# Both layer norms' subtract-and-scale on GpSimd, and attention units without a register loop

### What does this kernel compute?

```python
def _layernorm(x, axis=-1, eps=1e-05):
    m = jnp.mean(x, axis=axis, keepdims=True)
    v = jnp.var(x, axis=axis, keepdims=True)
    return (x - m) / jnp.sqrt(v + eps)

x = x + tanh(g_xattn[0]) * xattn(_layernorm(x), ctx, itok, 0, Wq, Wk, Wv, Wo, bo)
x = x + tanh(g_ffn[0]) * ffn(_layernorm(x), router_weight, router_bias, w_gate, w_up, w_down)

# xattn: softmax over masked scores, per head
scores = jnp.where(mask, NEG, jnp.einsum('bhqd,bhkd->bhqk', q, k))
attn = jnp.einsum('bhqk,bhkd->bhqd', softmax(scores / sqrt(HD)), v)
# ffn: every expert e is computed for every token, weighted by the router's combine
out = out + combine[:, e:e + 1] * (silu(xf @ w_gate[e].T) * (xf @ w_up[e].T) @ w_down[e].T)
```

### Which lines change?

The subtract-and-scale of both norms is issued on GpSimd, at the start of its step and right behind the power; VectorE no longer has them. VectorE waits for the second norm of the unit before ahead of overwriting its mean and variance. Every engine's steps are written out, without the register loop over steps 3 to 5.

```diff
-LOOP_FROM, LOOP_TO = 3, NU - 2
...
-        def pipeline(eng, step):
-            for u in range(-1, LOOP_FROM):
-                step(u)
-            with eng.Fori(LOOP_FROM, LOOP_TO) as u:
-                step(u)
-            for u in range(LOOP_TO, NU + 3):
+        def pipeline(step):
+            for u in range(-1, NU + 3):
                 step(u)
...
+            def normalise1(u):
+
+                pool.wait_ge(rstd1_ready, min(u + 2, len(X_CHUNKS)))
+                if past(u, 0):
+                    pool.wait_ge(xk_done, u + 1)
+                for j in range(2):
+                    col = bass.ds(2 * u + 2 + j, 1)
+                    last = nc.gpsimd.tensor_scalar(xh[:, j, :], tile_of(x_all, u + 1, j), mv1[:, col, 0], rstd1[:, col],
+                                                   ALU.subtract, ALU.mult)
+                last.then_inc(xh_ready, 1)
+
+            def normalise2(u):
+
+                pool.wait_ge(rstd2_ready, u - 1)
+                if live(u, -3):
+                    pool.wait_ge(x2_turned, u - 2)
+                for j in range(2):
+                    last = nc.gpsimd.tensor_scalar(xh2[:, j, :], tile_of(x1_all, u - 2, j), mv2[:, j, 0:1],
+                                                   rstd2[:, j:j + 1], ALU.subtract, ALU.mult)
+                last.then_inc(xh2_ready, 1)
+
             def step(u):
+                if live(u, 1):
+                    normalise1(u)
                 if live(u, -2):
                     pool.wait_ge(var2_ready, u - 1)
                     nc.gpsimd.tensor_tensor(rstd2[:, :], var2[:, :], minus_half[:, 0:2], ALU.pow).then_inc(rstd2_ready, 1)
+                    normalise2(u)
...
-            def layernorm2(u):
-
-                dve.wait_ge(rstd2_ready, u - 1)
-                if live(u, -3):
-                    dve.wait_ge(x2_turned, u - 2)
-                for j in range(2):
-                    last = nc.vector.tensor_scalar(xh2[:, j, :], tile_of(x1_all, u - 2, j), mv2[:, j, 0:1],
-                                                   rstd2[:, j:j + 1], ALU.subtract, ALU.mult)
-                last.then_inc(xh2_ready, 1)
-
             def step(u):
-                if live(u, 1):
-                    if isinstance(u, int) and u < LOOP_FROM:
-                        dve.wait_ge(rstd1_ready, min(u + 2, len(X_CHUNKS)))
-                    if past(u, 0):
-                        dve.wait_ge(xk_done, u + 1)
-                    for j in range(2):
-                        col = bass.ds(2 * u + 2 + j, 1)
-                        last = nc.vector.tensor_scalar(xh[:, j, :], tile_of(x_all, u + 1, j), mv1[:, col, 0], rstd1[:, col],
-                                                       ALU.subtract, ALU.mult)
-                    last.then_inc(xh_ready, 1)
...
                 if live(u, -2):
+                    if live(u, -3):
+                        dve.wait_ge(xh2_ready, u - 2)
                     for j in range(2):
                         last = nc.vector.bn_aggr(mv2[:, j, :], stats2[:, j, :])
...
-                if live(u, -2) and not step_is(u, NU):
-                    layernorm2(u)
...
                     silu_times_up(0, 1)
-                    layernorm2(u)
                     weighted(0, 0)
```

More of the change, by code:

```diff
@@ L327, in step @@
                     sp.dma_start(wd_f[:, :, :], a["wdT"].rearrange("(q p) d -> p q d", p=P)).then_inc(ld_wd, 16)
-            pipeline(sp, step)
+            pipeline(step)
             with sp.Fori(0, NG - 1) as g:
@@ L481, in yT_out @@
                 nc.scalar.copy(yT[:, :], ps_yT[:, :]).then_inc(yT_ready, 1)
-            pipeline(act, step)
+            pipeline(step)
             silu(0, FILL)
@@ L605, in _ @@
             pool.wait_ge(ld_tables, 16)
-            pipeline(pool, step)
+            pipeline(step)
             for q in range(FILL - 1, EP):
@@ L973, in step @@
                     last.then_inc(st2_ready, 1)
-                if step_is(u, LOOP_FROM - 1):
-                    dve.wait_ge(rstd1_ready, len(X_CHUNKS))
                 if step_is(u, NU - 2) or step_is(u, NU - 1):
@@ L979, in step @@
                     routing(route1, 4)
-            pipeline(dve, step)
+            pipeline(step)
             def group(g, last):
@@ L1310, in _ @@
             pe.wait_ge(ld_wk, 16)
-            pipeline(pe, step)
+            pipeline(step)
             for q in range(FILL, EP):
```

### What does the profiler show before the change?

The page is one execution under the profiler, slowest core; times in us unless marked ns, Lnnn a source line. Parts: engine busy times, 40 slices in busy tenths (PEclk is TensorE's granted clock), DMA queues, the critical chain, the costliest instruction groups (busy, mean ns, idle before and its releaser), DMA issues. The chain is left out here.

```text
span 211.6 us, 4505 instructions
## 1 busy us (share of the span) xinstructions
PE 177.5 (84%) x1392; PEld 126.6 (60%) x1392; DVE 180.0 (85%) x479; ACT 110.5 (52%) x227; POOL 103.5 (49%) x92
## 2 busy tenths in 40 slices
PE   0577979759879799797968896799998999999993
PEld 0224556537547466564746665686785888678871
DVE  1878999999797987979989899999999999965752
ACT  2115667536457374675646744278542754465451
POOL 5653839477452445454721106627452745376550
PEclk9999999999999999999999999699999999999999
DMA  4897010100000100000000000000001000100101
GB/s 109 239 360 266 25 29 25 29 25 0 28 25 2 47 0 25 25 6 25 3 0 3 0 2 5 0 0 0 0 2 50 0 0 0 50 0 0 53 0 50
DMA packets 9055, 7.96 MB, mean 38 GB/s; under 512 B 592, under 2 KB 8528, under 8 KB 9040
## 3 DMA queue, kind: packets, MB, share of 16 engines
q1 hardware_dynamic: 8608, 7.45, 11.2%
q10 hardware_dynamic: 432, 0.33, 0.8%
HBM read 6.72 MB, written 1.05 MB: 37 GB/s over the span
## 5 line engine op out<-in xcount | busy, mean ns | idle before, releaser
L546 POOL TENSOR_TENSOR hid_lo<-hid,hid_hi 128x512 fp32r<-128x512 f32 x31 | 40.2, 1299 | 42.4 <-ACT hid_hi L475 42.4
L553 POOL TENSOR_TENSOR k_exp<-kT,tables 128x1024 f32<-128x1024 f32 x15 | 30.1, 2007 | 30.7 <-DVE kT L899 20.1
L1037 PE MATMUL ps_scores<-k_exp,q_blk 128*128 128x512 f32 x64 | 34.2, 616 | 0.0
L352 ACT ACTIVATE probs<-s_sub 128x512 f32<-128x512 f32 x32 | 20.2, 631 | 19.3 <-DVE s_sub L663 19.2
L475 ACT CAST hid_hi<-hid 128x512 fp32r<-128x512 f32 x32 | 19.7, 617 | 16.8 <-DVE hid L824 16.8
L467 ACT ACTIVATE silu_g<-ps_scores 128x512 f32<-128x512 f32 x32 | 19.0, 597 | 15.1 <-PE ps_scores L1067 14.6
L815 DVE TENSOR_TENSOR gu<-silu_g,ps_scores 128x512 f32<-128x512 f32 x32 | 21.8, 681 | 4.7 <-PE ps_scores L1067 4.6
L824 DVE TENSOR_TENSOR hid<-gu,ps_pT 128x512 f32<-128x512 f32 x32 | 21.7, 681 | 2.9 <-PE ps_pT L1093 2.1
L663 DVE TENSOR_TENSOR s_sub<-ps_scores,s_max 128x512 f32<-128x512 f32 x32 | 22.0, 689 | 1.8 <-DVE s_max L654 0.6
L654 DVE TENSOR_REDUCE s_max<-ps_scores 128x8 f32<-128x512 f32 x32 | 21.9, 683 | 1.9 <-PE ps_scores L1037 1.8
L1019 PEld LDWEIGHTS ps_pT<-tables,probs 128*128 128x128 f32 x128 | 15.2, 142 | 8.6 <-issue 7.4
(11 more groups left out here) (137 smaller groups left out, 390.6 us busy)
## 6 DMA issues: line engine op xcount, KB each, us to landing
ctx_k<-in_ctxT SPq DMA_DIRECT2D x8, 128.0 KB, 2.4
ctx_v<-in_ctxT SPq DMA_DIRECT2D x8, 128.0 KB, 2.3
keys_tok<-in_itok SPq DMA_DIRECT2D x1, 896.0 KB, 9.2
out_x<-y_out SPq DMA_DIRECT2D x3, 256.0 KB, 2.3
wg_f<-in_wgT SPq DMA_DIRECT2D x1, 512.0 KB, 5.2
wu_f<-in_wuT SPq DMA_DIRECT2D x1, 512.0 KB, 6.0
expert_rows_f<-in_c_expert_rows SPq DMA_DIRECT2D x1, 512.0 KB, 6.7
wd_f<-in_wdT SPq DMA_DIRECT2D x1, 512.0 KB, 7.7
```

Of the source, the lines that this page charges most:

```text
L352: nc.scalar.activation(probs[:, j, 512 * b:512 * b + 512], flat(s_sub[:, j, HH * b:HH * b + HH, :]), ACT.Exp, scale=SM_SCALE).then_inc(pro ...
L546: nc.gpsimd.tensor_tensor(hid_lo[:, q % RING, :], hid[:, q % 2, :], hid_hi[:, q % RING, :].bitcast(F32), ALU.subtract).then_inc(hid_lo_rea ...
L553: nc.gpsimd.tensor_tensor(k_exp[:, j, :, :, :], kT[:, j, :, :].unsqueeze(2).broadcast_to([P, 2, HH, S]), head_mask[:, :].unsqueeze(1).unsq ...
L1037: nc.tensor.matmul(ps[j][:, b, :], q_blk[:, j, b, :], flat(k_exp[:, j, b, :, :]), start=False, stop=True).then_inc(scores_done, 1)
```

### What were the times without the change?

| | value |
|---|---|
| time, median of 3 runs | 214.32 us (213.63 to 214.56) |
| span of the profiled execution | 211.6 us |
| busy TensorE, VectorE | 177.5 us (84%), 180.0 us (85%) |
| busy ScalarE, GpSimd | 110.5 us (52%), 103.5 us (49%) |

### What was predicted before the run?

VectorE was taken to bound the kernel in the attention units. Savings of 9 us from five units and 2 us from unstretched instructions, less 1 us back, made 10 us: 204.5 us, between 199 and 210.5.

### What happened to the run time?

The edit saved 5.5% of the run time.

The kernel after takes 202.42 us (median of 4 runs, 202.31 to 202.64), the kernel before beside it 213.97 us. The ratio is 0.9448, with a 95% interval from 0.9411 to 0.9484; the medians lie 11.5 us apart. The profiled span falls from 211.6 to 200.8 us.

What follows compares the result with a forecast made beforehand.

Steps and rivals of the forecast that it cites:

- VectorE as the bound of the attention units, with five stretched second norms: Attention units: VectorE bounds the kernel; GpSimd's key expansion stretches some five second-norm pairs, each holding VectorE for 2.24 us.
- That VectorE ran almost without a gap: Attention units: VectorE's one regular pause is 1.12 us, before the masked keys, in a period of 12.93 us.
- the excess in the 13.9 us of all second norms: Second norm's 16 instructions on VectorE: 5.4 us of 13.9 us if unstretched, so 8.5 us excess, some five stretched pairs.
- The term of 1.8 us for each of five units, 9 us: Attention units: TensorE's 1.48 us wait for o_tok goes and some later VectorE work moves up, saving 1.8 us each.
- Counting the unrolling as nothing: Register loop: writing its steps out was taken to change the time by nothing.
- The 2 us from unstretched instructions, mostly where VectorE also carries the routing: Unstretched norm instructions taken off VectorE: perhaps 2 us more saved, mostly where VectorE also carries the routing.
- GpSimd's price of 0.35 to 0.65 us per instruction: GpSimd, four norm instructions per unit: each costs a quarter to half of 1299 ns, with 2 us free before the expansion.
- The 1 us back, for a first norm that comes late on GpSimd: First norm, now behind GpSimd's last work of the unit before: TensorE may wait for it, losing 1 us.

### Why was the prediction right, and which steps were not?

The main cause of the measured 11.5 us: VectorE's subtract-and-scale was held up by GpSimd instructions that ran beside it, and the change made that impossible by putting both on GpSimd. In the middle units the second norm's pair of instructions took 2.24 us beside a 1.90 us expansion of the keys, and 0.60 us when it was merely moved ahead of the expansion on VectorE. That move alone, with VectorE's work and the register loop unchanged, brought the kernel from 214.45 to 206.68 us. It also took the pair's plain 0.6 us out from between the masked keys and TensorE's wait, but a middle unit became 1.51 us shorter, more than that can explain. Beyond the loop written out, the second norm is worth 8.6 us of the gain; the first norm adds 1.7 us, and there the hold-up is argued from rows only; the written-out loop gives the rest.

- **VectorE as the bound of the attention units, with five stretched second norms, was right for the middle units.** A unit took 12.93 us, of which TensorE waited 1.48 us for VectorE. With the loop written out a unit takes 12.45 us with the second norm on VectorE and 11.24 us with it on GpSimd, 212.74 and 204.11 us for the kernel. That VectorE ran almost without a gap said too much: it was busy for 10.92 of the 12.93 us, and beside its pause of 1.12 us it had two of 0.22 us and one of 0.19 us. A sixth stretched pair, the last, of 1.62 us, was not counted: a pair that nothing holds up is busy for 0.58 to 0.60 us, so the excess in the 13.9 us of all second norms is 9.2 us, where the prediction had 8.5 us.
- **The term of 1.8 us for each of five units, 9 us, came near in its sum but not in its parts.** With the loop written out, the second norm alone on GpSimd gave 8.6 us. A middle unit became only 1.2 us shorter by it (12.45 to 11.24 us), because TensorE then limits the unit: its matmuls are busy for 11.13 us of it. The period from masked keys to masked keys that holds the first slow second norm became 2.4 us shorter (13.97 to 11.58 us), and the last pair, which was not counted, gave some 1.4 us where it stood (3.66 to 2.30 us between VectorE's steps for the experts before it and behind it). That these errors nearly cancelled is luck.
- **Counting the unrolling as nothing was wrong.** Written out alone it took the kernel from 214.45 to 212.74 us, 1.7 us; by the ratio of 0.9944 (0.9917 to 0.9972) it is 1.2 us, between 0.6 and 1.8 us.
- **The 2 us from unstretched instructions, mostly where VectorE also carries the routing, had the wrong source.** An unstretched first norm is worth nothing in a middle unit: 11.24 us with it on VectorE, 11.25 us with it on GpSimd. In the steps with the routing two unstretched second norms cost 0.4 us: from the last unit's masked keys to the third `hid`, the experts' weighted hidden columns, it is 34.00 us with them on VectorE (moved ahead of the masked keys, where nothing stretches them) and 33.63 us with them on GpSimd. The first norm gave its time in the early units, where four of its eight pairs were stretched to 1.57 to 1.86 us beside a memset and the split of the weights; no run separates that from VectorE's plain work there. The row of the first norm showed a maximum of 1.80 us beside a median of 0.34 us, and the prediction passed over it. With the second norm already on GpSimd, moving the first as well took the kernel from 204.11 to 202.42 us, 1.7 us where the prediction's 2 us less 1 us make 1 us.
- **GpSimd's price of 0.35 to 0.65 us per instruction was too low: it is 0.80 us.** It did no harm in the middle units, because GpSimd had waited 2.38 us before each first expansion and still waits 0.26 us after the change.
- **The 1 us back, for a first norm that comes late on GpSimd, was too little.** TensorE waits for it at the start, behind GpSimd's memset, and again behind the split of the weights:

```profile
8.98 0.66 PE L1015 MATMUL ps_front<-tables,xh 128*128 128x128 f32 x2 [2.11 <-POOL xh L560]
...
51.27 0.44 PE L1015 MATMUL ps_front<-tables,xh 128*128 128x128 f32 x2 [1.44 <-POOL xh L560]
```

These are rows of the timeline of the kernel after; the number in brackets is TensorE's wait and what ended it. Against the kernel with only the second norm on GpSimd, the first masked keys come at 10.09 instead of 8.38 us, and the unit behind the second wait takes 12.04 instead of 11.11 us: some 2.6 us. The early units between won some 4.0 us.

The kernel took 2.1 us less than the forecast of 204.5 us mainly because the loop, put at nothing, gave 1.2 to 1.7 us, and the first norm 1.7 us instead of 1 us. The second norm gave 8.6 us instead of 9 us.

The stretching agrees with the Trainium skill, page "SBUF — State Buffer", section "Who interferes with whom": a VectorE `tensor_scalar` whose operands allow it can run in a mode that takes the port pair shared with GpSimd, and whichever of the two engines begins second is blocked until the first is done. In the kernel before, GpSimd's memset ran from 5.26 to 7.07 us; the pair that VectorE began beside it at 5.36 us ended at 7.22 us. In a middle unit the second instruction of the pair began at 69.71 us, as did the expansion, so the trace does not tell which came first; the expansion ended at 71.61 us and the pair at 71.69 us. The page also says that a VectorE instruction with at most one SBUF input, outside the modes that take the shared pair, does not contend with GpSimd. The trace agrees: VectorE's addition of the attention output, which reads one tensor from PSUM and one from SBUF, takes 0.48 us with the expansion beside it (at 57.80 us in the kernel after) and 0.47 us with GpSimd idle (at 104.07 us).

Not tried: both norms on GpSimd with the loop kept. What the loop costs in that arrangement stays open.

### What carries over to other kernels?

Here a group of equal instructions whose mean (911 ns) lay far over its median (341 ns) had a few that another engine held up. Where a profile shows such a group, look at what GpSimd does beside just these before weighing how much work an engine has. Moving such an instruction to a pause where GpSimd is idle can be worth nearly as much as moving it to another engine: here 7.1 us (212.74 to 205.62 us) against 8.6 us (212.74 to 204.11 us), both with the loop written out. Once the hold-up is gone, look for the next bound, here TensorE at 11.13 of 11.25 us, before lightening the same engine further.

### What did the runs show of the hardware that was not expected?

- A GpSimd memset, which reads no tensor, holds a VectorE `tensor_scalar` up as well: the pair beside the 1.81 us memset took 1.86 us, and its unhindered twin 0.59 us.
- GpSimd's `tensor_scalar` with two scalars per partition takes 0.80 us for 128 elements per partition, where its `tensor_tensor` takes 0.72 us for 256.
- The register loop of three passes cost 1.2 us by the ratio and 1.7 us by the medians against the same steps written out; two of its passes are 12.93 us instead of 12.45 us each.
